# Elu's accumulator take and the plain layer norms on ScalarE, a setup block that loads data first, and a new order of the steps

**Profile.** One profiled execution on the slowest core, in us unless ns is written; L12 is line 12 of the kernel. 1 busy time (PEld: TensorE's weight loads), 2 busy tenths in 40 slices (PEclk: granted clock), 3 DMA queues, 4 the chain that ended last, 5 costly groups with the idle time before them and its releaser, 6 DMA issues. The chain is left out here.

```text
span 3487.5 us, 51213 instructions
## 1 busy us (share of the span) xinstructions
PE 3216.2 (92%) x17725; PEld 2296.0 (66%) x17908; DVE 2935.4 (84%) x8645; ACT 1567.5 (45%) x2727; POOL 310.8 (9%) x214
## 2 busy tenths in 40 slices
PE   5899899999999999999998999999999899999997
PEld 3666666666666666666676766666666666666665
DVE  4798888898789888899778988889877998888886
ACT  3434444434544444443454444444445344444443
POOL 0011110100001111110000111111000011111000
PEclk9999999999999999999999999999999999999999
DMA  5100101011100000002010000000200000000000
GB/s 165 45 16 1 49 1 49 1 67 43 37 13 1 1 25 1 37 19 91 13 37 1 1 25 1 37 1 31 79 25 25 1 1 25 1 25 1 1 1 25
DMA packets 43904, 88.92 MB, mean 25 GB/s; under 512 B 5984, under 2 KB 27904, under 8 KB 43648
## 3 DMA queue, kind: packets, MB, share of 16 engines
q1 hardware_dynamic: 43648, 85.65, 7.3%
HBM read 70.96 MB, written 14.68 MB: 25 GB/s over the span
## 5 line engine op out<-in xcount | busy, mean ns | idle before, releaser
L1296 PE MATMUL acc<-feat,p 128*128 128x258 f32 x4096 | 972.5, 388 | 36.3 <-ACT p L1455 32.2
L1296 PEld LDWEIGHTS acc<-feat,p 128*128 128x128 f32 x4096 | 777.0, 192 | 190.5 <-ACT p L1455 48.7
L1455 ACT ACTIVATE p<-xt,st 128x512 f32<-128x512 f32 x640 | 448.3, 720 | 657.3 <-DVE xt L1751 635.1
L1751 DVE SCALAR_TENSOR_TENSOR xt<-s_row,n8t,vu 128x512 f32<-128x512 f32 x768 | 552.6, 745 | 124.5 <-PE vu L1275 71.8
L1336 PE MATMUL vu<-yT,w1h 128*128 128x512 f16 x1536 | 459.5, 381 | 24.6 <-ACT ph L1467 9.1
L1464 ACT ACTIVATE p<-vu,b1c 128x512 f32<-128x512 f32 x384 | 264.0, 688 | 417.5 <-PE vu L1336 410.8
L1573 DVE CUSTOM_DVE_ANT_0 junk<-t_row,mask 128x512 bf16<-128x512 f32 x640 | 440.9, 739 | 3.3 <-ACT t_row L1419 2.1
L1479 POOL TENSOR_TENSOR rstd<-vare,neg_half 128x4 f32<-128x4 f32 x160 | 191.4, 1196 | 2826.5 <-DVE vare L1624 2826.5
L1350 PE MATMUL acc<-w2h,ph 128*128 128x256 f16 x1536 | 357.3, 273 | 1.8 <-DVE x_cur L1665 0.7
L1350 PE MATMUL acc<-w2l,ph 128*128 128x256 f16 x1536 | 357.0, 273 | 0.0
L1270 PE MATMUL vu<-maskT,ident_big 128*128 128x512 fp8e4 x768 | 298.8, 389 | 53.3 <-DVE xt L1751 43.3
(11 more groups left out here) (150 smaller groups left out, 4130.4 us busy)
## 6 DMA issues: line engine op xcount, KB each, us to landing
adj_sb<-in_adj_dram SPq DMA_DIRECT2D x64, 512.0 KB, 4.1
x_in<-in_x_dram SPq DMA_DIRECT2D x8, 1024.0 KB, 6.4
out_dram<-x_cur SPq DMA_DIRECT2D x16, 512.0 KB, 3.0
adj_sb<-in_L_gnn_W_dram SPq DMA_DIRECT2D x6, 1024.0 KB, 6.9
w1h<-w_split SPq DMA_DIRECT2D x9, 512.0 KB, 3.2
w1l<-w_split SPq DMA_DIRECT2D x9, 512.0 KB, 4.2
w2h<-w_split SPq DMA_DIRECT2D x9, 512.0 KB, 6.1
w2l<-w_split SPq DMA_DIRECT2D x9, 512.0 KB, 7.1
```

The costliest lines, as they stand in the source:

```text
L1296: last = pe.matmul(acc[:, c, 0:R], p32[:, s, c * P:(c + 1) * P], moving(g, a)[:, j, :], start=(j == 0), stop=(j == NC - 1 and a not in (0, ...
L1455: act.activation(p32[:, s, :], xt[:, A % RING, :], ACT.Exp, bias=t_j).then_inc(p_made, 1)
L1751: dve.scalar_tensor_tensor(out=xt[:, A % RING, :], in0=s8_row[g][:, half * HALF:(half + 1) * HALF], scalar=n8t[g][:, j:j + 1], in1=vu[:, T ...
```

**Timings so far.**

| | before |
|---|---|
| median of 3 | 3495.29 us (3494.31 to 3495.32) |
| profiled execution | 3489.31 us, its span 3487.5 us |
| TensorE busy | 3216.2 us (92%) |
| weight loads busy | 2296.0 us (66%) |
| VectorE busy | 2935.4 us (84%) |
| ScalarE busy | 1567.5 us (45%) |
| GpSimd busy | 310.8 us (9%) |
| mean granted TensorE clock | 0.977 |

**Task.**

```python
def _layernorm(x, axis=-1, eps=1e-05):
    m = jnp.mean(x, axis=axis, keepdims=True)
    v = jnp.var(x, axis=axis, keepdims=True)
    return (x - m) / jnp.sqrt(v + eps)
...
        Wh = jnp.matmul(h, W)
...
        e = e_i[:, :, None] + e_j[:, None, :]
        e = jax.nn.leaky_relu(e, negative_slope=ALPHA)
        e = jnp.where(adj == 0, MASK_VAL, e)
        attention = jax.nn.softmax(e, axis=2)
        h_prime = jnp.matmul(attention, Wh)
        return jax.nn.elu(h_prime)
...
            h = layernorm(x + agg, g1[l], beta1[l])
            ff = jax.nn.gelu(h @ W1[l] + b1[l], approximate=False) @ W2[l] + b2[l]
            x = layernorm(h + ff, g2[l], beta2[l])
...
        attn = jax.nn.softmax(scores, axis=2)
        h_prime = jnp.einsum('bnm,bmi->bni', attn, graph_input)
        return jax.nn.elu(h_prime)
...
        attention = jax.nn.softmax(e, axis=1)
        h_prime = jnp.einsum('bij,bjf->bif', attention, Wh)
        return _leaky(h_prime)
...
    x = _layernorm(x + _L0_gnn_ref(x, adj, L0_gnn_W, L0_gnn_a), axis=-1)
    x = _layernorm(x + _L1_gnn_ref(x, adj, ...), axis=-1)
    x = _layernorm(x + _L2_gnn_ref(x, adj, L2_gnn_W_fc, L2_gnn_W_attn), axis=-1)
    x = _layernorm(x + _L3_gnn_ref(x, L3_gnn_W, L3_gnn_a, adj), axis=-1)
```

**Patch.**

- For attentions 0 and 4 the accumulator is divided by the row sums on ScalarE (`grab`: four copies with a scale, then the exponential of all four) instead of on VectorE. VectorE inverts the row sums first. Elu's clipping (`clip`) is no step any more: exp is taken of the unclipped value and limited to 1 in the instruction that adds it. The -1 of Elu is left away, as the mean that the norm behind it subtracts contains it.
- The norms without gain and bias (`plain`) are applied by ScalarE as x * rstd + nmr, with nmr = -mean * rstd made by one small VectorE instruction. `rstd` has one buffer for each of the two graphs.
- The setup block loads the attention vectors, both projection weights, the first graph's x and two pieces of its adjacency; the layers' constants are loaded behind it, and their users wait for them. The two projection weights have separate places in the staging buffer.
- All of PLAN and BEGIN is laid out anew; of that only one slot's lines are shown.

```diff
@@ -23,6 +23,7 @@
 RING = 4
 FFN_RING = 6
 LAYERS = 3
+PLAIN = ("att0", "att4", "outer", "att5")
 
 
...
-    "acc_free": ("D", {"take": 4}), "elu_min": ("D", {"clip": 1}), "r3_made": ("D", {"scale": 1}),
-    "elu_exp": ("A", {"elu": 1}), "hb_made": ("G", {"b2": 1}),
-    "l3_copy": ("A", {"l3": 4}), "var_made": ("D", {"stats": 1}), "rstd_made": ("G", {"norm": 1}), "ln_made": ("D", {"norm": 1}),
+    "acc_free": ("D", {"take": 4}), "rinv_made": ("D", {"grab": 1}), "acc_read": ("A", {"grab": 4}), "r3_made": ("D", {"scale": 1}),
+    "elu_exp": ("A", {"grab": 1}), "hb_made": ("G", {"b2": 1}),
+    "l3_copy": ("A", {"l3": 4}), "var_made": ("D", {"stats": 1}), "rstd_made": ("G", {"norm": 1, "plain": 1}), "ln_made": ("D", {"norm": 1}),
+    "nmr_made": ("D", {"plain": 1}), "ln_plain": ("A", {"plain": 1}),
 }
...
-        ("take", 0, ("att", 4, 1), "D-0.5"),
-        ("clip", 0, (4, 1), "D1.5"),
-        ("elu", 0, (4, 1), "D2.75 A1.5"),
-        ("norm", 0, ("att4", 1), "D5.667 G3.06"),
+        ("grab", 0, ("att", 4, 1), "D14.9 A14.8"),
+        ("plain", 0, ("att4", 1), "D3.667 A3.5 G1.06"),
+        ("elu", 0, (4, 1), "D2.25"),
...
+        s_load, s_dve, s_pool, s_pe, s_wload = (
+            ctx.enter_context(nc.semaphore(f"setup_{n}")) for n in ("load", "dve", "pool", "pe", "wload"))
         stage = flat(x_cur[1][:, :, :])
         with nc.Block() as block:
             @block.sync
             def _(sp_):
-                for l in range(L):
-                    for k, a in enumerate((g1, beta1, b2, g2, beta2)):
-                        sp_.dma_start(lnc[:, l, k, :], a[l].partition_broadcast(P)).then_inc(s_load, 16)
-                    sp_.dma_start(score_v[:, l, :, :], attn_w[l].rearrange("(a d) -> a d", a=2).partition_broadcast(P)).then_inc(s_load, 16)
-                    with nc.allow_non_contiguous_dma(reason="bias as columns"):
-                        sp_.dma_start(b1c[:, l, :], b1[l].rearrange("(c p) -> p c", p=P)).then_inc(s_load, 16)
-                sp_.dma_start(ab[:, :], attn_b.partition_broadcast(P)).then_inc(s_load, 16)
+                sp_.dma_start(s8_row[0][:, 0:2 * D], a0.rearrange("d o -> (d o)").partition_broadcast(P)).then_inc(s_load, 16)
+                for w, weight in enumerate((W0, W3)):
+                    sp_.dma_start(stage[:, w * DC * D:(w + 1) * DC * D].rearrange("p (c d) -> p c d", c=DC),
+                                  weight.rearrange("(c p) d -> p c d", p=P)).then_inc(s_wload, 16)
+                    if w == 0:
+                        sp_.dma_start(x_in[0][:, :, 0:D], x[0].rearrange("(c p) d -> p c d", p=P)).then_inc(x_loaded_0, 16)
+                sp_.dma_start(s8_row[0][:, 2 * D:4 * D], a3.rearrange("d o -> (d o)").partition_broadcast(P)).then_inc(s_load, 16)
                 with nc.allow_non_contiguous_dma(reason="attention vector as columns"):
                     sp_.dma_start(a_col[:, :], W_attn[0].rearrange("(a o) -> o a", a=2)).then_inc(s_load, 16)
                 sp_.dma_start(e2[0:OUT, 0, :], W_fc).then_inc(s_load, 16)
-
-                sp_.dma_start(s8_row[0][:, 0:2 * D], a0.rearrange("d o -> (d o)").partition_broadcast(P)).then_inc(s_load, 16)
-                sp_.dma_start(s8_row[0][:, 2 * D:4 * D], a3.rearrange("d o -> (d o)").partition_broadcast(P)).then_inc(s_load, 16)
-                for w, weight in enumerate((W0, W3)):
-                    if w >= 1:
-                        sp_.wait_ge(s_wdone, w)
-                    sp_.dma_start(stage[:, 0:DC * D].rearrange("p (c d) -> p c d", c=DC),
-                                  weight.rearrange("(c p) d -> p c d", p=P)).then_inc(s_wload, 16)
+                for c in range(2):
+                    sp_.dma_start(adj_sb[:, c, :], adj[0, c * P:(c + 1) * P, :]).then_inc(adj_loaded[c], 16)
...
-                dve.wait_ge(s_load, 16 * (7 * L + 5))
+                dve.wait_ge(s_load, 16 * 4)
                 for k in range(2):
                     last = dve.tensor_scalar(e1[0:OUT, 1 + k, 0:P], e1[0:OUT, 0, 0:P], a_col[:, k:k + 1], None, ALU.mult)
                 link(last)
+                dve.wait_ge(s_wload, 32)
                 for w in range(2):
-                    dve.wait_ge(s_wload, 16 * (w + 1))
-                    src = stage[:, 0:DC * D].rearrange("p (c d) -> p c d", c=DC)
+                    src = stage[:, w * DC * D:(w + 1) * DC * D].rearrange("p (c d) -> p c d", c=DC)
                     for c in range(DC):
                         for k in range(2):
                             a_row = s8_row[0][:, (2 * w + k) * D:(2 * w + k + 1) * D]
@@ -977,7 +974,7 @@
                     link(last)
                     for k in range(2):
                         dve.tensor_copy(wg[:, w, :, D + k], wa[:, 2 * w + k, :])
-                    dve.tensor_copy(wg[:, w, :, 0:D], src).then_inc(s_wdone, 1)
+                    dve.tensor_copy(wg[:, w, :, 0:D], src)
...
+                return drained(g, kind, i, 1, c)
+
+            def drained(g, kind, i, half, c):
+
+                if kind == "att" and i in (0, 4):
+                    return acc_read, at(acc_read, "grab", g, kind, i, half) - 3 + c
+                return acc_free, at(acc_free, "take", g, kind, i, half) - 3 + c
+
+            def normed(g, name, half):
+
+                if name in PLAIN:
+                    return ln_plain, at(ln_plain, "plain", g, name, half)
+                return ln_made, at(ln_made, "norm", g, name, half)
 
...
+                    def load_constants():
+                        for l in range(L):
+                            for k, a in enumerate((g1, beta1, b2, g2, beta2)):
+                                sp_.dma_start(lnc[:, l, k, :], a[l].partition_broadcast(P)).then_inc(const_loaded, 16)
+                            sp_.dma_start(score_v[:, l, :, :], attn_w[l].rearrange("(a d) -> a d", a=2).partition_broadcast(P)).then_inc(const_loaded, 16)
+                            with nc.allow_non_contiguous_dma(reason="bias as columns"):
+                                sp_.dma_start(b1c[:, l, :], b1[l].rearrange("(c p) -> p c", p=P)).then_inc(const_loaded, 16)
+                        sp_.dma_start(ab[:, :], attn_b.partition_broadcast(P)).then_inc(const_loaded, 16)
+
+                    def load_adj(g, first=0):
+                        for c in range(first, NC):
                             e = at(mask_made, "mask", g, c)
                             if e > 2:
                                 sp_.wait_ge(mask_made, e - 2)
...
-                    load_x(0)
-                    load_adj(0)
+                    load_adj(0, 2)
                     load_x(1)
+                    load_constants()
                     load_adj(1)
                     split_weights(0)
...
-                            pe.wait_ge(acc_free, at(acc_free, "take", *PASSES[q], 0) - 3 + c)
+                            pe.wait_ge(*drained(*PASSES[q], 0, c))
...
-                        if name == "elu":
-                            act.wait_ge(elu_min, at(elu_min, "clip", g, *rest))
-                            act.activation(e2[:, :, :], e2[:, :, :], ACT.Exp).then_inc(elu_exp, 1)
+                        if name == "grab":
+                            half = rest[2]
+                            act.wait_ge(rinv_made, at(rinv_made, "grab", g, *rest))
+                            if e1_read:
+                                act.wait_ge(ln_plain, e1_read[-1])
+                            for c in range(HC):
+                                k = half * HC + c
+                                act.activation(e1[:, c, :], acc[:, c, 0:D], ACT.Copy, scale=rinv[:, k:k + 1]).then_inc(acc_read, 1)
+                            act.wait_ge(acc_read, at(acc_read, "grab", g, *rest))
+                            act.activation(e2[:, :, :], e1[:, :, :], ACT.Exp).then_inc(elu_exp, 1)
+                        if name == "plain":
+                            kind, half = rest
+                            act.wait_ge(nmr_made, at(nmr_made, "plain", g, *rest))
+                            xs = nodes((feat if kind == "outer" else x_cur)[G], half)
+                            src = e1 if kind in ("att0", "att4") else xs
+                            dst = nodes(x_in[G], half) if kind == "att0" else xs
+                            for c in range(HC):
+                                k = half * HC + c
+                                last = act.activation(dst[:, c, :], src[:, c, :], ACT.Identity, bias=nmr[G][:, k:k + 1],
+                                                      scale=rstd[G][:, k:k + 1])
+                            last.then_inc(ln_plain, 1)
+                            if kind in ("att0", "att4"):
+                                e1_read.append(at(ln_plain, "plain", g, *rest))
                         if name == "l3":
                             act.wait_ge(tile_done, TILES * (pass_index(g, "att", 5) + 1))
+                            if e1_read:
+                                act.wait_ge(ln_plain, e1_read[-1])
...
```

(116 more changed lines are left out.)

1076 lines of the change are left out of this document (521 added, 555 removed), and 28 rows, old and new, of the table BEGIN.

**Effect.** Slower: a run takes 1.1% more time than it did.

The changed kernel is slower: 3532.25 us (3528.82 to 3534.68) against 3494.8 us before, a ratio of 1.0108 with a 95% interval of 1.009 to 1.0125. I had forecast 3447 us.

The account below looks back on a forecast made before the run. The prediction took TensorE to bound the kernel, so that only its idle time could shrink: 3495 us less 20 at the start and 28 in the steady state gives 3447 us, range 3414 to 3472 us.

Parts of the forecast that it names:

- The steady state wins 28 us: Over four stretches of some 220 us and the new order between them, fewer waits for maximum and exponential save 28 us.
- The change can only shorten TensorE's idle time of 271 us: Whole kernel: TensorE is busy 3216.2 of 3487.5 us with unchanged matmuls, so only its 271 us of idle time can shrink.
- The case for slower: 96 moved blocks in ScalarE's order delay the next tile's exponential, 0.4 us each, 38 us more: 3513 us; slower had chance 0.04.
- 146 us of new work for ScalarE: Steady state: ScalarE gains 128 + 256 instructions of about 0.38 us, 146 us, and has room for them.
- 20 us at the start: Kernel start: of TensorE's waits of 21.3 us for setup and 12.0 us for the first x, 20 us are saved.

**Why the prediction was wrong.**

The measured outcome was 3532 us, 1.1% slower, where I had forecast 3447 us and 93% for faster. The kernel before takes 3495 us.

**Main cause.** Handing Elu's accumulator copies and the plain norms from VectorE to ScalarE cost more than it gave, and the new order recovered only part of it. The new setup by itself took 3481 us. On top of it, with the old order of steps, the copies alone cost 12 us (3493 us), the norms alone 54 us (3535 us), both together 63 us (3544 us). Some of the norms stood up to 2.7 tiles earlier there than on VectorE; other places for them in the old order were not tried, so 54 us is their cost at these places. The new order with both is the changed kernel, 47 us over the setup alone by the ratios (3532 us). With the new order but all work back on VectorE the kernel took 3578 us, so the order can't be judged apart from who does the work: where VectorE does it the old order is better by 97 us, where ScalarE does it the new one by 16 us.

**Where the time is.** Against the kernel with the new setup alone, TensorE's idle time rose from 240.5 to 267.2 us (span less busy time: 3479.7 - 3239.2 and 3526.3 - 3259.1), 27 us. The same 17908 matmuls were busy for 19.9 us longer (3239.2 and 3259.1 us), as the mean clock fell from 0.974 to 0.968, which is 181 and 226 us at the half clock. Together that is the 47 us between the spans. In the old order TensorE's idle time rose by 22 us with the copies alone, 36 us with the norms alone and 45 us with both. With the copies alone its busy time fell by 11 us at a clock of 0.979, which is why they cost 12 us only. The stretches from one pass's first exponential to the next, in the last pair of graphs, show both; this pair takes 17.5 us longer in the changed kernel. First the kernel with the new setup alone, attention 0 of the first graph, of the second, the six slots of attentions 1 to 3, and all behind:

```profile
2638.30:2698.70 60.40, 57.29 (x318) 41.14 (x318) 46.19 (x138) 30.80 (x61) 3.92 (x3) 0.98 0.06 18
2698.70:2751.30 52.60, 45.05 (x215) 31.02 (x214) 48.01 (x153) 16.97 (x29) 2.38 (x2) 0.95 0.00 1
2751.30:3264.00 512.70, 497.44 (x2943) 350.39 (x2944) 451.06 (x1320) 240.33 (x373) 62.08 (x39) 0.99 0.03 9
3264.00:3479.70 215.70, 184.36 (x862) 135.04 (x859) 164.61 (x491) 82.12 (x174) 11.21 (x10) 0.94 0.03 10
```

Then the changed kernel:

```profile
2667.40:2734.00 66.60, 58.82 (x323) 42.71 (x322) 45.31 (x139) 40.31 (x84) 3.69 (x4) 0.93 0.05 17
2734.00:2787.00 53.00, 46.48 (x214) 31.99 (x212) 37.59 (x127) 25.31 (x44) 1.72 (x2) 0.95 0.00 1
2787.00:3304.70 517.70, 502.91 (x2966) 353.01 (x2967) 447.82 (x1291) 245.31 (x384) 61.78 (x39) 0.99 0.03 9
3304.70:3526.30 221.60, 183.34 (x838) 134.50 (x836) 146.54 (x451) 107.13 (x231) 10.28 (x10) 0.93 0.03 10
```

The columns are the length in us, busy time of TensorE, its weight loads, VectorE, ScalarE and GpSimd, and then TensorE's clock. The first graph's attention 0 is the largest single step, 60.4 to 66.6 us: ScalarE is busy for 9.5 us more, and the clock falls from 0.98 to 0.93. VectorE, although relieved of its norms and copies, has the same busy time there, as other steps moved in. In the last line VectorE has 18 us less to do and ScalarE 25 us more, and the stretch is 6 us longer.

**"The steady state wins 28 us" had the wrong sign.** This is the step that failed: the 28 us won were 47 us lost. I took VectorE's relief as something that could only return waits, and ScalarE as an engine with room, because it was busy for 107 of 220 us. But each engine runs its program in order, and ScalarE makes the exponential, the row copies and the mask copies on which TensorE's next work hangs. A block that is put between them can delay them all, however low the mean busy share is. With the copies alone on ScalarE, TensorE waited 15.3 us for the drained accumulator, where the same wait for VectorE had been 1.1 us, and 21.8 instead of 15.7 us for the row copies. With the norms alone, VectorE waited 42.4 us for ScalarE's norms ahead of the score columns, and TensorE 10 us more for the maximum and 8 us more for a row copy. VectorE's 137 us of relief bought no time; its idle time ahead of the maximum only rose from 124.5 to 272.4 us. The Trainium skill, in "Perfetto Trace Analysis", section "Optimizing Scalar/DVE Operations", says that where VectorE is saturated it may make sense to give some work to ScalarE; here VectorE was busy for 84% and did not set the pace, and the move lost.

**"The change can only shorten TensorE's idle time of 271 us" failed as well.** The premise was that no matmul changes. Idle time rose, and so did the busy time of the unchanged matmuls, by 19.9 us, since a lower clock makes them longer. The 271 us were also too many: the trace of before lacks the records of 183 matmuls, and the kernel with the setup alone, with none missing and 9 us faster, has 240.5 us.

**The case for slower was right in part.** I had named it: 96 moved blocks (32 times the copies, 64 norms), each able to hold up the next tile's exponential, 0.4 us each, 3513 us. That ScalarE's order would carry the loss was right. The copies fit the named wait: 12 us for 32 blocks, with TensorE's wait for the exponential up from 33.8 to 40.6 us. The norms don't: 54 us for 64 blocks is 0.84 us each, and that wait stayed at 34.0 us. They held up VectorE instead, which stood before their readers, and through it the maximum. That the 47 us of the changed kernel come to 0.49 us for each of the 96 blocks, near the 0.4 us, is therefore partly luck. Its chance of 0.04 was too low.

**"146 us of new work for ScalarE" was too low.** I had priced all 384 instructions at 0.38 us, from a copy with constants. The accumulator copies, scaled by a column of numbers, took 467 ns, and the norms, with a column for scale and one for bias, 589 ns: 49.5 + 132 us, 35 us more than said (successive ones overlap, so the busy time is less than the sum of their lengths). The Trainium skill, in "ScalarE: Activation LUTs", section "What ACT_TABLE_LOAD costs", states that an instruction with immediate scale and bias takes 186 ns + 0.833 ns per element and that each per-partition pointer operand adds about 93 ns. For 256 elements that is an estimate from the page of 399, 492 and 585 ns; by it my sum for ScalarE would have been 213 us for the instructions one by one. The trace agrees within 25 ns, at 380, 467 and 589 ns. On VectorE the norms had cost 410 ns each, so the move made this work dearer. That their length matters also shows: with the norms cut to 8 columns, 79 instead of 132 us on ScalarE, the kernel took 3517 us, 14 us less.

**"20 us at the start" came to 9 us.** The direction was right, and so was the reason for not counting the whole 33 us. With the setup alone changed the first waits fell from 33.3 to 24.7 us, and 9.9 us of those 24.7 were new ones for the masks and the maximum. In 27 to 60 us the granted clock was 0.81, against 1.00 before, so some of the rest may lie there; that was not measured apart.

**The clock took a share that I had not priced.** The time at the half clock rose from 160 us before to 226 us. Within 13.6 us at the end of an attention 0, where TensorE is busy for only 6.04 us, the granted clock is 0.78, a mixture of 2.4 and 1.2 GHz: 1.00 at first, 0.81 and then 0.50, which lasts into the next pass. In passes that are 97% busy it is 0.99. The Trainium skill, in "TensorE: Matmul & The Clock Gate", section "HAM oscillation — how this bites in real kernels", says of long DMA waits between groups of matmuls that the engine is throttled again and the next group starts at half speed; the trace agrees in that the work behind the slack starts at 0.50, though the waits here are for VectorE and ScalarE.

**Two later theories were not borne out.** One was that the new order loses time because it bunches small steps behind the last tile of a pass. The gap is there: 13.7 us between the last aggregation and the next score matmul, against 2.9 us before. With that gap cut to 4.1 us the kernel was 15 us slower. But this does not clear the gap, since the edit also made VectorE wait 2.9 us for ScalarE's Elu exponential ahead of the next maximum and left TensorE idle for 4.9 us there; the pass with the next one took 125.0 instead of 119.6 us. The other was that the order of attentions 1 to 3 carries a part. It is not shown: with the old order there the time was 3526 us, within the uncertainty of 3532.

**What stays open** is the share of the remaining loss in the changed kernel. Taking 53 of the norms' 132 us away from ScalarE gave back about 14 of the 47 us. Candidates for the rest are the remaining length of the norms, the copies, the hand-offs from VectorE to GpSimd to VectorE to ScalarE for each norm, and the order, bunching included. The hand-offs are visible: in the changed kernel ScalarE stands idle for 57.4 us ahead of the norms and 28.4 us ahead of the copies, nearly all of it until VectorE's small instruction is done, and cutting the norms short left this as it was (57.1 and 27.8 us). How the loss splits among these was not measured.

**What to carry to other kernels.**

When one engine bounds the kernel, ask of a move between two others not which has the lower busy share, but what stands behind the moved block in the receiving engine's program and who waits for it; a half-idle engine that hands over one small result after another has no room in the way that its mean shows. Price the moved instruction in its new form, with its operands, and add the hand-offs that it creates. An order made for one assignment of work is part of it: test the two apart before either is believed, since here the new order with the old assignment was the slowest of all.

**What the runs showed of the hardware.**

- ScalarE's time for 128x256 fp32 depends on its scale and bias operands: 380 ns with constants (from PSUM), 467 ns with a column for the scale (from PSUM), 589 ns with columns for both (from SBUF, so this step holds the change of source too). A form with both columns on 128x8 takes 383 ns.
- The half clock can outlast the slack that it follows and fall on the next pass. In the changed kernel the clock was 0.50 for the last 4.3 us of a slack stretch, in which TensorE was busy for 1.49 us, and for the 2.7 us of full work behind it. With the slack stretch closed and a wait of 4.9 us behind it instead, the clock of the pass was 1.00 instead of 0.93, and that of the next 0.88 instead of 0.95.
